# A selective state space layer with a mixture of experts: a new opening, and tile 0's sum over states by ScalarE and TensorE instead of VectorE

**Trace summary.** One profiled execution on the slowest core, in us unless ns is written; L12 is line 12 of the kernel. 1 busy time (PEld: TensorE's weight loads), 2 busy tenths in 40 slices (PEclk: granted clock), 3 DMA queues, 4 the chain that ended last, 5 costly groups with the idle time before them and its releaser, 6 DMA issues. The chain is left out here.

```text
span 1586.9 us, 30634 instructions
## 1 busy us (share of the span) xinstructions
PE 1469.3 (93%) x9216; PEld 1212.7 (76%) x9216; DVE 1434.7 (90%) x2884; ACT 1211.2 (76%) x1789; POOL 848.9 (53%) x510
## 2 busy tenths in 40 slices
PE   3265699999999999999999999999999999999998
PEld 1134488978888887978888887878888888889887
DVE  0698999999999999999999999999999999999443
ACT  3655688888888888888888888988888888865332
POOL 1758573846556364665546375665737474661000
PEclk9566899999999999999999999999999999999999
DMA  4232111211112121201212121111302111110000
GB/s 151 72 102 67 55 61 42 85 44 43 45 42 87 41 87 41 73 15 46 80 41 87 41 85 32 53 44 41 93 27 93 61 49 51 48 37 14 1 8 7
DMA packets 50455, 86.91 MB, mean 55 GB/s; under 512 B 4647, under 2 KB 32804, under 8 KB 50340
## 3 DMA queue, kind: packets, MB, share of 16 engines
q1 hardware_dynamic: 49540, 82.52, 16.0%
q10 hardware_dynamic: 800, 3.14, 0.5%
HBM read 80.93 MB, written 4.72 MB: 54 GB/s over the span
## 5 line engine op out<-in xcount | busy, mean ns | idle before, releaser
L608 POOL TENSOR_TENSOR hb<-soft,bbc 128x1024 f32<-128x1024 f32 x256 | 620.2, 2444 | 229.5 <-PE turn L990 196.7
L1043 PEld LDWEIGHTS eo_bank<-w_sb,gated 128*128 128x128 f32 x3840 | 468.3, 192 | 36.4 <-issue 13.1
L1043 PE MATMUL eo_bank<-w_sb,gated 128*128 128x128 f32 x3840 | 488.6, 276 | 3.5 <-DVE o L895 1.6
L819 DVE SCALAR_TENSOR_TENSOR acc<-turn,c_sb,acc 128x256 f32<-128x256 f32 x960 | 405.1, 476 | 6.0 <-PE turn L990 4.5
L663 ACT ACT_TABLE_LOAD x297 | 381.1, 1283 | 5.2
L990 PE MATMUL turn<-ident,hb 128*128 128x128 f32 x2048 | 310.1, 282 | 54.9 <-DVE hb L807 25.5
L990 PEld LDWEIGHTS turn<-ident,hb 128*128 128x128 f32 x2048 | 250.6, 145 | 114.3 <-DVE hb L807 48.1
L748 ACT ACTIVATE s<-h 128x512 f32<-128x512 f32 x384 | 221.8, 597 | 146.6 <-PE h L1029 135.9
L807 DVE TENSOR_TENSOR_SCAN hb<-decay,hb 128x512 f32<-128x512 f32 x256 | 321.1, 1283 | 6.6 <-issue 6.6
L807 DVE TENSOR_TENSOR_SCAN hb<-decay_bank,hb 128x512 f32<-128x512 f32 x256 | 311.4, 1216 | 12.8 <-POOL hb L608 9.5
L883 DVE TENSOR_TENSOR gated<-h,s 128x512 f32<-128x512 f32 x384 | 255.9, 681 | 44.2 <-PE h L1029 34.7
(11 more groups left out here) (87 smaller groups left out, 1411.1 us busy)
## 6 DMA issues: line engine op xcount, KB each, us to landing
bbc<-b_rows SPq DMA_DIRECT2D x128, 512.0 KB, 5.2
x_in<-x_dram SPq DMA_DIRECT2D x16, 256.0 KB, 2.9
x_cur<-x_dram SPq DMA_DIRECT2D x16, 256.0 KB, 3.8
out_dram<-o SPq DMA_DIRECT2D x16, 256.0 KB, 2.4
gated<-w_all_dram ACTq DMA_DIRECT2D x1, 1534.5 KB, 10.4
hb<-w_all_dram ACTq DMA_DIRECT2D x1, 1534.5 KB, 13.8
w_sb<-w_all_dram SPq DMA_DIRECT2D x5, 192.0 KB
b_rows<-cbT SPq DMA_DIRECT2D x16, 32.0 KB, 1.6
```

Of the source, the lines that this page charges most:

```text
L608: pool.tensor_tensor(hb[:, arg % HB_RING, :, :], du[:, h, :].unsqueeze(1).broadcast_to((P, GN, TOK)), bbc[:, r, :].rearrange("p (n t) -> p ...
L819: dve.scalar_tensor_tensor(acc[:, blk, :], turn_bank[pair][:, i * DI:(i + 1) * DI], c_sb[:, blk, n:n + 1], acc[:, blk, :], ALU.mult, ALU.add)\
L1043: mm = pe.matmul(eo_bank[:, blk * P:(blk + 1) * P], gated[:, k % GATED_RING, blk * P:(blk + 1) * P], w3_sb[:, pair, :], start=(n == 0), st ...
```

**Old kernel.**

| what | us |
|---|---|
| median of 3 runs | 1590.1 (1587.66 to 1590.45) |
| the profiled execution | 1588.72 |
| its span | 1586.9 |
| TensorE matmul busy | 1469.3 (93%) |
| VectorE busy | 1434.7 (90%) |
| ScalarE busy | 1211.2 (76%) |
| GpSimd busy | 848.9 (53%) |

**Task.**

```
x = x + mamba(layernorm(x)):
    u, res = split(x @ W_in)                      # 256 channels each
    u      = silu(u)
    delta  = softplus(u @ W_delta + b_delta)
    B, C   = u @ W_B, u @ W_C                     # 16 states
    A      = -exp(A_log)
    h[t]   = exp(delta[t] * A) * h[t-1] + delta[t] * B[t] * u[t]      # 256 channels x 16 states
    y[t]   = sum over the 16 states of h[t] * C[t]
    out    = ((y + u * D_param) * silu(res)) @ W_out
x = x + moe(layernorm(x)):
    one shared and 8 routed experts (4 chosen by softmax over the chosen gates), each
    (sigmoid(h) * h * v) @ W3, with h = x @ W1, v = x @ W2, 341 hidden channels
```

**Modification.**

- The opening. w_in and a_log get semaphores of their own (`w_in_in`, `a_in`) and are issued behind x; the other eight small loads are waited for where tile 0 first needs them (`bt`, `dz`, `ud`). ScalarE takes the exponential of A_log before it issues the two big weight loads. Tile 0's `wi` and `dz` products go to four banks of their own (`FIRST_BANK`: the three `h_bank` and `eo_bank`), without the wait for `side`. TensorE runs products of the identity with itself (`stay_busy`) ahead of `xT` (16), `wi.0` (4) and `bt` (3) of tile 0. VectorE does the whole splitting of w1 and w2 (`split`: copy, then subtraction) right behind tile 0's `ln`. Tile 1's `rstd` stands behind tile 0's `dbu.5`.
- Tile 0's sum over states. `first` and `sum` of tile 0 are gone. ScalarE's new step `prod.m`, for all 32 m, multiplies the turned states with C into the ring `s` (two instructions of 128x256), and TensorE's new step `accum.m` (four products 128x128 with the identity) transposes them back and adds them up in `h_bank[0]` and `h_bank[1]`. `yT` of tile 0 is gone too; `z` reads the two banks. `prod.m` waits for `turned`, and from m = 4 on for `accum.(m-4)`; `turn.m` of tile 0 waits for `prod.(m-2)`.
- The order lists. HEAD and TAIL are rewritten on all engines; apart from the steps named they hold the same entries, and the LOOPs are unchanged. Up to tile 1's `c` VectorE has 32 scans of tile 0 and 7 of tile 1 in both orders.

The order lists after, up to where tile 0's sum is complete:

```diff
 PE_HEAD
+0:xT.0 0:wi.0.1 0:bt.0 0:dz.0.1 0:ct.0 0:turn.0.1.2 0:accum.0 0:wi_res.0 0:turn.3.4 0:accum.1.2 0:turn.5
+0:accum.3 0:wi_res.1 0:accum.4.5 0:turn.6.7.8.9 1:xT.0 0:accum.6 0:turn.10 1:wi.0 0:accum.7 0:turn.11 0:accum.8
+0:turn.12 0:accum.9.10.11 0:turn.13 0:accum.12 1:wi.1 0:accum.13 1:bt.0 0:turn.14.15.16 1:dz.0 0:turn.17
+0:accum.14.15 0:turn.18.19 1:dz.1 0:accum.16.17.18 0:turn.20 1:ct.0 0:turn.21 0:accum.19 0:turn.22.23 0:accum.20
+0:turn.24 0:accum.21.22 0:turn.25.26 0:accum.23 0:turn.27 0:accum.24 0:turn.28.29 0:accum.25.26.27 0:turn.30.31
+1:turn.0.1 0:accum.28.29.30.31 1:turn.2.3.4 0:wo.0
...
 ACT_HEAD
+0:xn.0 0:xT.0 0:wi.0.1 0:bt.0 0:zb.0.1 0:soft.0 0:decay1.0 0:ud.0.1 0:decay0.0 0:decay1.1.2.3
+0:decay0.1.2 0:decay1.4 0:prod.0 0:decay1.5 0:prod.1 0:decay1.6 0:decay0.3 0:prod.2 0:decay1.7 1:xn.0 0:decay0.4
+0:prod.3.4 0:decay1.8 0:wi_res.0 0:decay0.5 0:decay1.9 0:wi_res.1 0:prod.5 0:decay0.6 0:prod.6.7 0:decay0.7
+0:prod.8.9 1:xT.0 0:decay0.8 0:decay1.10 0:prod.10 0:decay0.9 0:decay1.11.12.13 0:decay0.10 0:prod.11.12
+0:decay0.11 1:wi.0 0:prod.13 1:wi.1 0:decay0.12 0:decay1.14.15 1:bt.0 0:prod.14 0:decay0.13 0:prod.15.16
+0:decay0.14 0:prod.17 0:decay0.15 1:zb.0 0:prod.18.19 1:zb.1 1:soft.0 0:prod.20.21 2:xn.0 0:prod.22.23.24
+1:decay1.0.1.2 1:decay0.0 0:prod.25.26 1:decay0.1 0:prod.27 1:decay1.3.4 1:decay0.2 0:prod.28.29 1:decay0.3
+1:decay1.5.6 0:prod.30.31 1:decay0.4.5 1:first.0.1
...
 DVE_HEAD
+0:ln.0 0:scan0.0 0:scan1.0 0:scan0.1 1:ln.0 0:c.0 0:scan1.1 0:scan0.2 2:ln.0 0:scan0.3 0:scan1.2 0:scan0.4
+0:scan1.3 0:scan0.5 0:scan1.4 0:scan0.6 0:scan1.5 0:scan0.7.8.9.10.11 0:scan1.6.7.8.9 0:scan0.12.13.14
+0:scan1.10.11.12.13.14.15 0:scan0.15 1:scan0.0 1:scan1.0 1:scan0.1.2.3 1:scan1.1 1:scan0.4 3:ln.0 0:z.0.1 1:c.0
...
 POOL_HEAD
-0:rstd.0 1:rstd.0 0:delta.0 0:du.0 0:dbu.0.1.2.3.4.5.6.7.8.9.10.11.12.13.14.15 2:rstd.0 1:delta.0 1:du.0
+0:rstd.0 0:delta.0 0:du.0 0:dbu.0.1.2.3.4.5 1:rstd.0 0:dbu.6.7.8.9.10.11.12.13.14.15 2:rstd.0 1:delta.0 1:du.0
```

The code, cut to its core:

```diff
+FILLERS = {("xT", 0): 16, ("wi", 0): 4, ("bt", 0): 3}
+        FIRST_BANK = {("wi", 0): h_bank[0], ("wi", 1): h_bank[1], ("dz", 0): h_bank[2], ("dz", 1): eo_bank,
+                      ("zb", 0): h_bank[2], ("zb", 1): eo_bank}
+        def wait_product(eng, arg):
+            if arg < 2:
+                eng.wait_ge(first_ready, 2 * (arg + 1))
+            else:
+                eng.wait_ge(product_ready, 2 * (arg - 1))
 def load_small():
+                sp_eng.dma_start(w_in_sb[:, :], w_in).then_inc(w_in_in, 16)
+                sp_eng.dma_start(a_sb[:, :, :], a_log.rearrange("(k p) n -> p k n", p=P)).then_inc(a_in, 16)
...
 ScalarE
+                    elif step == "prod":
+                        n, pair = divmod(arg, 2)
+                        act.wait_ge(turned, arg + 1)
+                        act.wait_ge(c_ready, 1)
+                        if arg >= S_RING:
+                            act.wait_ge(accumulated, arg - S_RING + 1)
+                        for i in range(2):
+                            act.activation(s[:, arg % S_RING, i * DI:(i + 1) * DI], turn_bank[pair][:, i * DI:(i + 1) * DI],
+                                           ACT.Copy, scale=c_sb[:, 2 * pair + i, n:n + 1])\
+                               .then_inc(first_ready if arg < 2 else product_ready, 1)
...
             act.preload_act_table_set(EXP_TABLE)
+            act.wait_ge(a_in, 16)
+            act.activation(a_sb[:, :, :], a_sb[:, :, :], ACT.Exp).then_inc(a_exped, 1)
             act.wait_ge(blank, 2)
             for dst, src, landed in ((stage_in, w1_all, w1_in), (stage2_in, w2_all, w2_in)):
                 act.dma_start(dst, src.rearrange("p (g c) -> p g c", g=GROUPS)).then_inc(landed, 16)
-            act.wait_ge(small_in, 16 * SMALL)
-            act.activation(a_sb[:, :, :], a_sb[:, :, :], ACT.Exp).then_inc(a_exped, 1)
 VectorE
+            def split(whole, landed, hi, lo, nth):
+                dve.wait_ge(landed, 16)
+                dve.tensor_copy(hi[:, :], whole).then_inc(w_hi, 1)
+                dve.wait_ge(w_hi, nth)
+                dve.tensor_tensor(lo[:, :], whole, hi[:, :].bitcast(F32), ALU.subtract).then_inc(w_lo, 1)
...
                     if first(turn) and step == "ln":
...
-                    if first(turn) and step == "c":
-                        cut_lo(False)
-                        cut_lo(True)
+                        split(stage, w1_in, w1h, w1l, 1)
+                        split(stage2, w2_in, w2h, w2l, 2)
 TensorE
+            def stay_busy(times):
+                for _ in range(times):
+                    pe.matmul(turn_bank[0][:, 0:P], ident[:, :], ident[:, :], start=True, stop=True)
...
                     elif step == "bt":
                         pe.wait_ge(wi_ready, count(turn, NH, NH))
+                        if first(turn):
+                            pe.wait_ge(small_in, 16 * SMALL)
...
+                    elif step == "accum":
+                        n, pair = divmod(arg, 2)
+                        wait_product(pe, arg)
+                        for i in range(2):
+                            blk = 2 * pair + i
+                            for h in range(NH):
+                                mm = pe.matmul(h_bank[h][:, blk * P:(blk + 1) * P],
+                                               s[:, arg % S_RING, (NH * i + h) * P:(NH * i + h + 1) * P], ident[:, :],
+                                               start=(arg == 0 and i == 0), stop=(arg == FILLS - 1 and i == 1))
...
+                        mm.then_inc(accumulated, 1)
...
-            pe.wait_ge(small_in, 16 * SMALL)
```

More of the change, by code:

```diff
@@ L83 @@
+15:bbc.0.1.2 12:store.0 15:bbc.3.4 14:load_cur.0 15:bbc.5.6.7 13:store.0 15:load_cur.0 14:store.0 15:store.0
 """
 PE_HEAD = """
[L85 to L88, removed]
@@ L748, in program @@
                         act.activation(s[:, arg % S_RING, :], h_bank[2 * arg % H_RING][:, :], ACT.Silu).then_inc(s_ready, 1)
-                    if first(turn) and (step, arg) in (("wi", 1), ("soft", 0)):
-                        cut_hi(step == "soft")
                 wanted = table_after(ORDER["act"][1], None)
@@ L937, in program @@
                 for turn, step, arg in entries:
+                    own_bank = first(turn) and (step, arg) in FIRST_BANK
+                    if first(turn):
+                        stay_busy(FILLERS.get((step, arg), 0))
                     if step == "xT":
@@ L951, in program @@
                         pe.wait_ge(xnT_ready, count(turn, 1, 1))
-                        side_free(last)
+                        if first(turn):
+                            pe.wait_ge(w_in_in, 16)
+                        if not own_bank:
+                            side_free(last)
                         tile = arg + (NH if step == "wi_res" else 0)
-                        pe.matmul(side[:, :], w_in_sb[:, tile * P:(tile + 1) * P], xnT[:, :], start=True, stop=True)\
+                        pe.matmul(bank_of(turn, step, arg)[:, :], w_in_sb[:, tile * P:(tile + 1) * P], xnT[:, :], start=True, stop=True)\
                           .then_inc(side_full[step], 1)
@@ L957, in program @@
                         pe.wait_ge(wi_ready, count(turn, NH, NH))
-                        side_free(last)
+                        if first(turn):
+                            pe.wait_ge(small_in, 16 * SMALL)
+                        if not own_bank:
+                            side_free(last)
                         for k in range(NH):
-                            mm = pe.matmul(side[:, :], w_delta_sb[:, k, arg * P:(arg + 1) * P], u[:, k, :],
+                            mm = pe.matmul(bank_of(turn, step, arg)[:, :], w_delta_sb[:, k, arg * P:(arg + 1) * P], u[:, k, :],
                                            start=(k == 0), stop=(k == NH - 1))
@@ L1046, in program @@
                         mm.then_inc(w3_done, 1)
-                    if step in SIDE:
+                    if step in SIDE and not own_bank:
                         last = (turn, step, arg)
             pe.wait_ge(consts, CONSTS)
-            pe.wait_ge(small_in, 16 * SMALL)
             bodies(pe, "pe", program)
```

377 lines of the change are left out of this document (188 added, 189 removed).

**Effect.** Run time went down by 1.2%.

| | before | after |
|---|---|---|
| median (range), 4 runs each, us | 1588.88 (1585.93 to 1590.45) | 1570.3 (1567.3 to 1571.47) |
| span of the profiled execution, us | 1586.9 | 1569.5 |
| first scan S, us | 51.92 | 31.95 |
| tile 1's coefficient copy C, us | 141.94 | 122.92 |
| from S to C, us | 90.0 | 91.0 |

The changed kernel takes 0.9882 of the time before, interval 0.986 to 0.9905. The forecast was 1562.5 us, its own range 1554 to 1571: the direction and the range hold, and the kernel is 8 us slower than forecast. The two marks say more than the total. The first scan comes 20.0 us sooner where 12 were expected, and the stretch from S to C, which was to shrink from 90 to 77 us, didn't shrink at all. Two errors of 8 and 14 us point in opposite directions, so the total is nearer than its parts.

A forecast was written before the change was run, and what follows sets the result against it. An idle opening, then VectorE's pace, then a TensorE tail were taken to bound the kernel. First scan at 39.9 plus 77 puts the copy at 117, 24.9 us sooner; 1588.7 - 26.1 = 1562.6, predicted as 1562.5, range 1549 to 1582.

The forecast's parts named there:

- the signs given: First scan near 40, splits done before it, copy near 117, VectorE idle some 20 us, ScalarE near 90% busy, middle unchanged.
- S = 39.9: Opening: B/C product starts at 18.5 instead of 26.64, then 21.4 us to the first scan; bounds 31.7 and 45.7.
- the clock term: Opening, TensorE: fillers raising the clock before bt would save 3.6 us, a later fall cost 1.8; neither was counted.
- S to C = 77: First scan to tile 1's coefficient copy: 77 us instead of 90, copy at 117; bounds 68 and 101 us.
- 8.5 us of waits: First scan to coefficient copy: allowance for ScalarE, TensorE and GpSimd handing work round, added to ScalarE's 68.5 us.
- priced as a turn: TensorE: each of 32 accumulating groups costs a turn, 1.11 us low or 0.63 high; 60 to 65 us counted altogether.
- ScalarE's sum: ScalarE from its first decay to the coefficient copy: 73.3 us of work, 25.1 of them the 64 products.
- Covers: Opening costs put at nothing: splits on VectorE done by 25 to 33 us, fillers, SP's earlier load of tile 1's x.
- B: Rival: TensorE stays at the low clock, mean 0.65, and becomes the bound; copy at 130, 1576 us; chance 0.14.
- D: Rival: ScalarE's queue locks into a ring, 4.0 us a pair, deciding from 3.2; copy at 168, 1614 us; chance 0.05.
- C: Rival, not the copy: prologue buys little, small loads at 22, first scan 46, copy 123; 1569 us; chance 0.08.
- E: Rival: waits vanish and bt starts early; first scan 36, copy 68 us later; 1550 us; chance 0.10.

The follow-up runs named there:

- mended opening: New opening on the earlier kernel's orders and VectorE sum, tile 1's rstd, its normalisation and tile 2's statistics moved later: 1570.26 us, ratio 0.988 to the kernel before.
- the kernel with both moves: Changed kernel with tile 1's rstd behind 0:dbu.2 on GpSimd and tile 2's statistics behind 0:scan0.6 on VectorE: 1558.69 us, ratio 0.9795 to the kernel before.

**Why the prediction came out as it did.**

The total fell inside the range partly by luck. S came 8 us sooner than forecast and the stretch behind it took 14 us longer. The second error alone (39.9 + 91.0) would have put C at 131 and the time near 1576, outside the forecast's own range. Of the signs given, the middle and the splits came out, while ScalarE is busy 75% of S to C (near 90% forecast) and VectorE idle 35.7 us of it (some 20 forecast): 20.7 behind ScalarE's decays and 9.7 behind x.

1. **What bounds the kernel, and that C carries to the end: right, within about 3 us.** The middle and tail are unchanged, the coefficient copies of tiles 2 to 11 come 17.7 to 20.0 us sooner, those of tiles 12 to 15 15.5 to 16.9, and the span is 17.4 shorter. The forecast let the end gain 1.2 us more than C; it gained 1.6 less. That is 2.8 us of the miss, and the later C (122.92 against 117) is the rest.
2. **S = 39.9: 8 us too late, two terms of the sum.** "Bias is still issued near 10.6" was wrong. Its slow issue was itself an effect of the big loads in flight: with them behind a_log, SP's issues take 0.43 to 0.49 us each and bias goes out at 5.77. That moved bt from 18.5 to 14.16 (4.3 us, of which the run with the loads first shows 3.0; there bias goes out at 9.50 and not 10.57, so a part has another cause). I knew that the loads moved and let only their harm count. The other 3.6 us are the clock term, which I had worked out and left at zero: bt and the first delta product ran at the high level. The clock rose without the fillers as well. When it rises varies: in the run of the sum alone, with the old opening, bt took 3.59 us and the first delta product already 1.95. So this term is measured, but what decides it isn't shown. (The lower bound is 31.3 by its own terms, 13.5 + 21.4 - 3.6, and not 31.7.)
3. **S to C = 77: 14 us too short, and 9 of them are one step that failed.** The prediction named tile 1's `rstd`, moved on GpSimd, only as a wait removed from the front of the delta step. What it delays was not followed: tile 1's normalisation on ScalarE, with tile 0's decays queued behind it; the reuse of the x buffer; SP's load of tile 2; and `2:ln`, with tile 0's scans behind it. The sum took its two statistics groups as 2.4 us of work and not as a wait. The stretch runs 91.0 us; with both steps moved 81.75. The 8.5 us of waits that the sum allowed had no such chain in them.
4. **The accumulation was priced as a turn: too low.** A group is four products against the identity like a turn, but a turn's are transposing ones and have one record each, where the trace has two for each of these: 1.06 us against 0.60 at the high level. In the changed kernel:

```profile
58.04 0.60 PE L1044 MATMUL turn<-ident,hb 128*128 128x128 f32 x4
...
58.47 1.06 PE L1053 MATMUL h<-ident,s 128*128 128x128 f32 x8
```

   TensorE's 64.0 us lie inside the 60 to 65 counted, but at the mean clock that was granted (0.84) the price of a turn would have made it some 58 (75 at 0.65, scaled): a cheap price and a cautious clock cancel. The price shows where the accumulations end the stretch: 3.0 us of VectorE waiting, and S to C 3.1 us shorter once two of them stand earlier. A part of these 3 us is the clock, as the block of 5.35 us at a granted 0.69 took 3.74 at 1.00. With the stall and this taken out, S to C is 78.7, against the 77 forecast; the remaining 1.7 us aren't traced.
5. **ScalarE's sum: right.** 72.4 us from the first decay to C, against 73.3. That it is the new bound is half right: with the stall gone, taking work off it brings C forward by less than the work (2.0 of 4.9 us, 1.8 of 2.6), and moving products to VectorE brings nothing.
6. **Covers: right.** Splits done by 23.05 (25 to 33 forecast); fillers and SP's earlier load of x cost nothing to see.
7. **Rivals.** B (TensorE held at the low level) fails: the granted clock is 0.55 from 35 to 45 us, 1.00 from 72 to 110 us and 0.87 from there to C, with a mean of 0.84 where B needs 0.65. The mended opening with turns alone has a mean of 0.64 from S to C, the kernel with accumulations 0.92. That the accumulating products lift the clock and turns hardly do agrees with what the Trainium skill ("TensorE: Matmul & The Clock Gate", part 4, PE-mode transpose) says of transposes. But TensorE also has more to do with them (61.1 of 81.7 us, against 50.2 of 87.0), and no run separates the kind of the products from their amount; and the earlier trace rows have a stretch of turns at 1.00. D, the ring on ScalarE, is not reached: tile 0's pairs take 2.8 us each with the stall in them, against the 3.2 from which it decides. C and E are each half there, a fast opening and long waits, and the total lies near C's 1569 for another reason.

The windows behind point 7, S to C: the mended opening with the old sum, then the kernel with both moves.

```profile
31.20:118.20 87.00, 50.21 (x176) 30.50 (x176) 78.86 (x110) 47.20 (x71) 63.58 (x32) 0.64 0.29 92
```

```profile
31.90:113.60 81.70, 61.07 (x420) 51.51 (x420) 56.47 (x66) 67.73 (x130) 68.04 (x32) 0.92 0.30 98
```

**What to carry to other kernels.**

When a step moves, follow its result to the last reader: what buffer that frees, what load waits for the buffer, and what is queued behind the load's first reader on each in-order engine. Taking the work off a bound engine pays only when its remaining instructions don't wait in the wrong place, so after such a change look for an engine at 0 busy before looking for one at 90%. A duration that was measured while something else was in flight, such as the time of a DMA issue, is not a constant once that something is moved.

**What the runs showed of the hardware.**

- **SP's time to issue a DMA depends on what is in flight.** 0.43 to 0.49 us each with the two 1.5 MB loads behind, up to 2.84 us (for 4 KB) with them in front. Landing too: `w_delta` 3.2 against 9.8 us, `w_out` 2.5 against 9.4. ScalarE issues the big loads and SP the small ones. The Trainium skill ("DMA: Bandwidth & Descriptors", Queues, rings and completion order) says that each DMA engine takes turns between the queue rows that have work for it, so a second queue is no second set of engines; the landings agree. That the issue itself stretches is what these rows add.
- **A copy from fp32 to fp32r runs at twice the pace of a subtraction.** 128x3072 on VectorE took 1.76 us, and 3.36 for the subtraction of the same size. The Trainium skill ("VectorE: DVE Perf Modes", The perf-mode tier table) gives fp32 copies in SBUF twice the rate of a two-tensor operation; the trace agrees, and fp32r counts like fp32 here.
- **An fp32 product of 128x128 against the identity has two records where the transposing one has one**, 1.06 against 0.60 us for four. Accumulating isn't the reason: the 16 filler products ahead of `xT`, which don't accumulate, have 32 records.
- **The same subtraction took 3.35 or 5.50 us** in one kernel (the sum alone): the long one starts 2.3 us before GpSimd's products end, the short one runs while GpSimd stands still. In the kernel before the long one starts 1.4 us before they end and takes 4.59. The excess, 2.2 and 1.2 us, is about the overlap. That the two engines share something is a reading of these rows; no run here takes one of them away.
